# Two-sequence macaron block on eight cores: the second sequence one tile behind, its weights from bf16 copies, one output block moved

## Chip, cores and metric

One Trainium2 chip, eight cores, the same program on each with other data: two of the sixteen sequences per core. The metric is the device time of the slowest core in microseconds, the median of several runs.

## The reference, cut to what matters

A layer of three residual parts on x of [16, 4096, 1024]: half a small feed-forward part (FFN), an attention-like part without a token by token product, and the same FFN again.

```
x = x + 0.5 * ffn(layernorm(x))
x = x + attn(layernorm(x))
x = x + 0.5 * ffn(layernorm(x))

ffn(x):  s = x @ Win + bin              # 1024 -> 64
         g = sum_h relu(s*W1 + b1)*W2   # 16 hidden values per channel
         return (g + b2) @ Wout + bout  # 64 -> 1024
attn(x): mixed_q = x @ Wq ; mixed_k = x @ Wk         # 1024 x 1024
         pooled_q = softmax over the sequence of (mixed_q @ Wqa) times mixed_q, by head
         pooled_k = the same of mixed_k * pooled_q with Wka
         return (pooled_k * mixed_q) @ Wt + mixed_q
```

Both poolings need the whole sequence before any token's output can be made. With them known, attention is one 1024 x 1024 matrix M on each token.

## The kernel before, in words

A sequence is 8 tiles of 512 tokens (`NT`, `TT`), a tile 4 blocks of 128. Work comes in stages, each engine's program written out by hand and tied by semaphores:

- **Stage A** (`phase_a`), the first sequence only: per tile, TensorE turns the tokens (`turn`, L586), projects them on `wa_s` (`project_tile`, L563), runs the first FFN, and corrects sums. The projections xy go to memory (`xy_store`, L357).
- **Stage B** (`phase_b`, once for each sequence si): a softmax over the sequence, a pooling of all tokens on TensorE (`pooled`, L667 and L677), a product with Wq (`project`, L693), with Wk transposed (L723), the key scores (`key_x` L701, `key_g` L708), a second softmax, pooling and product (with Wk), then the scaling of Wt by VectorE (L1238) and M in 24 pieces (L756, L778) into `m_s`.
- **Stage C** (`phase_c`), steps k of 4 blocks b. For k below 8 a block's *products* with M (L810, L813, L823) give x2, written over x by VectorE (`x2`, L1275). The second FFN of tile k-1 runs beside (input L544, eight hidden pairs L1002 on VectorE, sums L554 on TensorE), and the *outputs* of tile k-2 (TensorE L832, VectorE `x3` L1356, then a store by SP, L401), one block late: `late(k, b)` puts a tile's last block in the next step's block 0.

In stage C of the first sequence the second sequence's stage A runs beside ("joined"). Tile t of it is projected in step t + lag (block 2, L563), its FFN runs in step t + lag + 1, and its correction (block 1, L571, L573) and inverse row (block 3, L858) in step t + lag + 2. `lag` is 2. So this stage has NT + lag + 2 = 12 steps, the last four without products; in the second sequence it has 11, the last three without.

**Where buffers come from.** Tokens of the second sequence, transposed, are loaded by POOL over `xT_s` of the same tile number (L425), when the first sequence's products of that tile are done. Tokens in plain order (`xN_s`, L420) go to the slot of the tile two before, half a tile at a time, when `x3` of that half is done; the first two go to slots 6 and 7, whose tokens SP has copied to `keep_s` (L392) at the end of stage B. ScalarE squares a new tile's tokens in step t + lag (`sq_x0`), after that step's second block and the correction's `inverse1` (L1426). Output blocks go through four slots of `ob_s`.

**Weights.** Wq, Wk transposed and Wk lie in memory as f32, and a DMA of POOL's queue turns them into bf16 as it loads. `r1_s` holds Wk transposed and then Wt, `r2_s` Wq and then a bf16 copy of centred Wq transposed (`wqc_d`, L387), `m_s` Wk until M is written. Before stage B of the second sequence POOL waits until the last outputs are stored and issues Wq, Wk transposed and Wk (L470 to L472). `r1_s`, `r2_s`, `keep_s` and `ob_s` share one buffer, `r_s` in the profile. In the first sequence POOL loads Wt (L477) once TensorE has used Wk transposed (semaphore `p_wk`).

**Order on the queues.** SP's program (`sync_program`) goes through its stores and loads in order, each behind its own wait; POOL's (`gpsimd_program`) likewise. On VectorE a step is: `moments(k-1)`, then per block `x2`, parts of `extras`, `scaled(k-1)` after `x2` of block 0, `x3`, hidden pairs, correction or projection.

## Time and profile before

| | |
|---|---|
| median of 3 runs | 811.44 us (811.39 to 813.01) |
| the profiled execution's own time | 814.78 us |
| its span, slowest core (6) | 813.2 us; the others 804.4 to 812.3 |
| TensorE busy | 633.9 us, 78% |
| VectorE, ScalarE, POOL busy | 453.2, 279.7, 38.6 us |
| stage A | to about 153 us |
| stage B, first sequence | to 252.8 us |
| stage C, first sequence | to 508.9 us, products until 452.3 us |
| stage B, second sequence | to 615 us |
| stage C, second sequence | to 813.2 us |

Times in rows are microseconds from the span's start. PE is TensorE, DVE VectorE, ACT ScalarE, SPq a DMA issued by SP. "x8" counts instructions. A bracket at a row's end is idle time of that engine just before it and what ended it; "issue" means that nothing in the profile ended it.

### The profile page before, as it was taken

To read this page: it belongs to the slowest core of one execution; us is meant where nothing else is said; L and a number is where in the kernel's file an instruction comes from. 1 tells how busy PE (TensorE), PEld (TensorE's weight loads), DVE (VectorE), ACT (ScalarE), POOL (GpSimd) and SP (SyncE) were. 2 spreads that over 40 slices of the span, in tenths; PEclk is the share of its full clock that TensorE was granted. 3 is DMA by queue.
4 is the path that set the end of the run, shared out by engine and by line. 5 is a ranking of instruction groups with operands and counts; after the bars stand their busy time and mean duration, and the time that the engine had idled before them with its cause. 6 is when DMAs were issued, how large, how long until landed. Compare 5 with 4: busy or idle time off the path is not lost.

```text
span 813.2 us, 18019 instructions; the slowest of 8 cores (804.4 to 813.2 us)
## 1 busy us (share of the span) xinstructions
PE 633.9 (78%) x6496; PEld 383.1 (47%) x6558; DVE 453.2 (56%) x1187; ACT 279.7 (34%) x559; POOL 38.6 (5%) x60
## 2 busy tenths in 40 slices
PE   1367776575899999999989674555899999999974
PEld 1355655374455445544445342554455444444441
DVE  3263667513413557776777775222423557777776
ACT  0873876300021235454545354000111233323320
POOL 1111000000001001000100001000000000000000
PEclk9977879555799999999999765555899999999996
DMA  8999991938515536777666846994000002222125
GB/s 234 150 182 196 171 166 30 119 56 181 73 32 155 112 59 141 171 189 181 134 143 169 175 167 130 164 171 156 1 1 2 7 33 111 85 111 110 79 104 233
DMA packets 39496, 99.32 MB, mean 122 GB/s; under 512 B 5292, under 2 KB 9644, under 8 KB 37744
## 3 DMA queue, kind: packets, MB, share of 16 engines
q0 software_dynamic: 18912, 45.01, 36.2%
q1 hardware_dynamic: 20496, 53.14, 18.6%
q8 instruction: 55, 0.90, 0.4%
q14 instruction: 33, 0.27, 0.1%
HBM read 102.76 MB, written 40.11 MB: 176 GB/s over the span
## 4 chain that ended last, share of the span: by engine, by line
PE 64%; DVE 14%; issue 11%; DMA 4%; ACT 4%; DVEq 1%; another core or an unknown queue 0%; SPq 0%; ACTq 0%
PE psum L810 24%; PE psum L778 6%; PE psum L813 4%; PE psum L563 3%; PE psum L677 3%; PE psum L823 3%; PE psum L832 3%; PE psum L554 3%; DVE hbuf_s L1002 2%; DMA r_s<-wqT_l 2%; DMA xy_d<-xy_s 2%; DVE r_s L1356 2%; PE psum L756 2%; PE psum L701 2%; PE psum L544 1%
## 5 line engine op out<-in xcount | busy, mean ns | idle before, releaser
L810 PE MATMUL psum<-m_s,xT_s 128*128 128x512 bf16 x985 | 260.8, 378 | 4.4 <-DVE r_s L1356 3.1
L1420 ACT ACTIVATE junk_s<-xN_s 128x1024 bf16<-128x1024 bf16 x120 | 126.8, 1057 | 174.5 <-DVE xN_s L1275 169.6
L810 PEld LDWEIGHTS psum<-m_s,xT_s 128*128 128x128 bf16 x1024 | 97.6, 97 | 119.2 <-issue 5.1
L1275 DVE SCALAR_TENSOR_TENSOR xN_s<-psum,stat_r,xN_s 128x512 bf16<-128x512 f32 x112 | 83.5, 748 | 95.3 <-PE psum L823 95.3
L813 PE MATMUL psum<-m_s,xT_s 128*128 128x130 bf16 x512 | 112.9, 221 | 1.4
L1002 DVE TENSOR_SCALAR hbuf_s<-sT_s,pairs_s,nb_s 128x512 bf16<-128x512 bf16 (+1 forms) x208 | 79.0, 442 | 1.9 <-PE psum L554 1.1
L1356 DVE TENSOR_TENSOR r_s<-psum,xN_s 128x512 f32<-128x512 f32 x112 | 71.3, 681 | 5.6 <-PE psum L832 3.2
L554 PE MATMUL psum<-hbuf_s,w2d_s 128*64 128x256 bf16 (+1 forms) x416 | 51.0, 351 | 11.6 <-DVE hbuf_s L1002 11.0
L813 PEld LDWEIGHTS psum<-m_s,xT_s 128*128 128x128 bf16 x512 | 49.4, 97 | 7.6
L778 PE MATMUL psum<-r_s 128*128 128x512 bf16 (+1 forms) x314 | 51.2, 321 | 0.4
L563 PE MATMUL psum<-wa_s,xT_s 128*128 128x146 bf16 (+1 forms) x512 | 44.3, 257 | 4.2 <-DVE xT_s L1015 2.3
L823 PE MATMUL psum<-mg_s,gte_s 128*128 128x512 bf16 x125 | 47.2, 378 | 0.0
L586 PE MATMUL psum<-eyeb_s,xN_s 128*128 128x128 bf16 x256 | 22.0, 252 | 31.6 <-ACT xT_s L1453 15.1
L563 PEld LDWEIGHTS psum<-wa_s,xT_s 128*128 128x128 bf16 x512 | 41.3, 114 | 10.0 <-issue 9.9
L832 PE MATMUL psum<-wx_s,gte_s 128*128 128x512 bf16 x118 | 40.8, 424 | 3.2 <-DVE r_s L1356 1.3
L1253 DVE CAST m_s<-psum 128x512 bf16<-128x512 f32 (+1 forms) x24 | 13.2, 558 | 51.2 <-PE psum L778 40.2
L1527 ACT ACTIVATE m_s<-psum 128x512 bf16<-128x512 f32 (+1 forms) x24 | 11.6, 491 | 84.7 <-PE psum L756 45.8
L554 PEld LDWEIGHTS psum<-hbuf_s,w2d_s 128*64 128x64 bf16 x416 | 23.6, 120 | 31.4 <-issue 29.1
L778 PEld LDWEIGHTS psum<-r_s 128*128 128x128 bf16 x320 | 26.4, 96 | 25.4 <-issue 0.6
L544 PE MATMUL psum<-eyeb_s,st_s 128*64 128x128 bf16 x256 | 14.6, 239 | 29.5 <-DVE st_s L1331 15.4
L1426 ACT ACTIVATE stat_t<-stat_t,small_s 128x4 f32<-128x4 f32 x48 | 14.2, 296 | 67.6 <-DVE stat_t L1033 34.8
L586 PEld LDWEIGHTS psum<-eyeb_s,xN_s 128*128 128x128 bf16 x256 | 18.7, 114 | 34.1 <-issue 33.7
(208 smaller groups left out, 772.4 us busy)
## 6 DMA issues: line engine op xcount, KB each, us to landing
out<-r_s SPq DMA_DIRECT2D x64, 512.0 KB, 2.9
xN_s<-xN POOLq DMA_DIRECT2D x8, 1024.0 KB, 21.5
xN_s<-xN POOLq DMA_DIRECT2D x16, 512.0 KB, 7.0
xT_s<-xT POOLq DMA_DIRECT2D x8, 1024.0 KB, 10.7
r_s<-wqT_l SPq DMA_DIRECT2D x1, 4096.0 KB, 18.5
r_s<-wq_l POOLq DMA_DIRECT2D x2, 2048.0 KB, 26.8
m_s<-wk_l POOLq DMA_DIRECT2D x2, 2048.0 KB, 23.4
r_s<-wkT_l POOLq DMA_DIRECT2D x2, 2048.0 KB, 27.1
```

Source lines behind the costliest of these rows:

```text
L554: mm = e.matmul(sums_out(f, v), w2d_s[:, u, :], h_out(f, u)[:, :, 256 * v:256 * v + 256], start=(u == 0), stop=(u == NP - 1))
L563: mm = e.matmul(out, xT_s[:, t, c, blk(b)], wa_s[:, c, 0:ncol], start=(c == 0), stop=(c == NCH - 1))
L586: mm = e.transpose(turned[b % 2][:, blk(c)], xn(0, 4 * t + b)[:, blk(c)], eyeb_s[:])
L778: mm = e.matmul(pb[u % 4][:, 0:cs.stop - cs.start], r2_s[:, j, blk(c)], r1_s[:, j, cs], start=(j == 0), stop=(j == NCH - 1))
L810: e.matmul(out[:], xT_s[:, k, c, blk(b)], m_s[:, c, half(v)], start=(c == 0), stop=False)
L813: e.matmul(ext, xT_s[:, k, c, blk(b)], m_s[:, c, D:ME], start=(c == 0), stop=False)
L823: e.matmul(out[:], gte_s[:, blk(4 * k + b)], mg_s[:, half(v)], start=False, stop=True).then_inc(S["p_mm"], 1)
L832: e.matmul(pb[2 * (i % 2) + v][:], gte_s[:, blk(4 * k + b)], wx_s[:, half(v)], start=True, stop=True).then_inc(S["p_o"], 1)
L1002: e.tensor_scalar(out=h_out(f, u), in0=h_in(f), scalar1=pairs_s[:, 0, u:u + 1], scalar2=nb1_s[:, u:u + 1], op0=ALU.mult, op1=ALU.max).then ...
L1275: e.scalar_tensor_tensor(out=x, in0=banks[:, v, :], scalar=stats["r1"][:, nb:nb + 1], in1=x, op0=ALU.mult, op1=ALU.add).then_inc(S["v_x2"], 1)
L1356: e.tensor_tensor(out=ob_s[:, slot, half(v)], in0=banks[:, v, :], in1=xn(si, nb, True)[:, half(v)], op=ALU.add).then_inc(S["v_x3"], 1)
L1420: e.activation(out=junk_s[:], in_=x, func=AF.Square, bias=0.0, scale=1.0, accum_out=stats[key][:, nb:nb + 1]).then_inc(S[name], 1)
```

## The change

The last step of stage C's first pass goes (`lag` 1, 11 steps). With it each part of the second sequence comes one step earlier: projections in steps 1 to 8, its FFN in 2 to 9, corrections in 3 to 10. Its transposed tile t now goes to slot (t-1) mod 8. Tile 7 of the first sequence is copied by SP to `keepT_s`, which takes two of the four output slots; the first pass stores through the other two. Tile 5's last output block is made in step 7 instead of step 8, in both passes. `scaled` moves in between the two halves of `x2`. Wq, Wk and Wk transposed are written to memory as bf16 in the first sequence ("park") by SP; the second sequence fetches these, Wk in step 8 and the others at the end of stage C, on SP. The first Wt load waits for all three parks.

```diff
+    keepT_s = r12_s[:, NCH * ME // 2:NCH * ME // 2 + NCH * TT // 2].bitcast(BF16)...
-    lag = 2
+    lag = 1
+    def xt(si, t, in_c=False):
+        if in_c and joined(si) and t == NT - 1:
+            return keepT_s
+        return xT_s[:, (t - si) % NT]
+    def ob_slot(si, n):
+        return 2 + n % 2 if joined(si) else n % 4
-        return NT + lag + 2 if joined(si) else NT + 3
+        return NT + max(lag + 2, 3) if joined(si) else NT + 3
-    def late(k, b):
-        return (k, b - 1) if b > 0 else (k - 1, 3)
+    def outs(k, b):
+        if (k, b) == (NT, 0):
+            return []
+        j, jb = (k - 2, b - 1) if b > 0 else (k - 3, 3)
+        blocks_out = [(j, jb), (j, 3)] if (k, b) == (NT - 1, 3) else [(j, jb)]
+        return [o for o in blocks_out if 0 <= o[0] < NT]
@@ sync_program
+        def park(n, dst, buf):
+            e.wait_ge(S[n], 16)
+            e.dma_start(out=dst.rearrange("c p n -> p c n"), in_=buf).then_inc(S["d_park"], 16)
         for t in range(NT):
             xy_store(0, t)
+            if t == NT - 2 and nseq > 1:
+                park("ld_wq", wqb_d, r2_s)
+                park("ld_wk", wkb_d, m_s[:, :, 0:D])
...
+        if nseq > 1:
+            park("ld_wkT", wkTb_d, r1_s[:, :, 0:D])
         for si in range(nseq):
...
             for k in range(2):
                 xy_load(si, k)
+            if si == 0 and nseq > 1:
+                e.wait_ge(S["d_park"], 48)
             if si > 0:
+                fetch("ld_r1b", wkTb_d, r1_s[:, :, 0:D])
+                for s in range(2, 4):
+                    e.wait_ge(S["d_ob%d" % s], 16 * 2 * NT * si)
+                fetch("ld_r2b", wqb_d, r2_s)
                 e.wait_ge(S["d_wtb"], 16)
                 e.wait_ge(S["p_wk"], si + 1)
...
             if joined(si):
                 e.wait_ge(S["p_m"], 24 * (si + 1))
+                e.dma_start(out=keepT_s, in_=xt(si, NT - 1)).then_inc(...)
@@ sync_program, stage C
+                    if b == 0 and joined(si) and k == NT:
+                        e.wait_ge(S["p_mm"], 8 * NT * (si + 1))
+                        fetch("ld_wkb", wkb_d, m_s[:, :, 0:D])
@@ gpsimd_program
+                e.wait_ge(S["d_keep%d" % KEEP], 16 * si)
+                xt_load(si, 0)
...
-                        if b == 0 and j + 2 < NT:
+                        if b == 0 and j + 3 < NT:
                             e.wait_ge(S["p_mm"], 8 * ((si - 1) * NT + j + 3))
-                            xt_load(si, j + 2)
+                            xt_load(si, j + 3)
...
-                for s in range(4):
-                    e.wait_ge(S["d_ob%d" % s], 16 * NT * si)
-                e.dma_start(out=r2_s, in_=wq_l).then_inc(S["ld_wq"], 16)
-                e.dma_start(out=r1_s[:, :, 0:D], in_=wkT_l).then_inc(S["ld_wkT"], 16)
-                e.dma_start(out=m_s[:, :, 0:D], in_=wk_l).then_inc(S["ld_wk"], 16)
             if si == 0:
                 e.wait_ge(S["p_wk"], 1)
+                if nseq > 1:
+                    e.wait_ge(S["d_park"], 48)
                 e.dma_start(out=r1_s[:, :, 0:D], in_=wt_l).then_inc(S["ld_wt"], 16)
@@ vector_program, stage C
                 for v in range(2):
+                    if v == 1 and between is not None:
+                        scaled(between)
                     e.wait_ge(S["p_mm"], 2 * n + 1 + v)
...
-                        x2(k, b)
+                        x2(k, b, k - 1 if b == 0 and k > 0 else None)
```

## Rows read from the trace of the kernel before

**Rows 1.** Windows (from:to, length, busy per engine, clock, DMA share, GB/s), steps 1 to 4:

```profile
271.10:291.40 20.30, 18.74 (x133) 9.86 (x134) 11.77 (x33) 5.67 (x11) 0.56 (x1) 1.00 0.31 59
291.40:315.35 23.95, 22.45 (x171) 12.53 (x174) 15.05 (x39) 11.32 (x21) 1.26 (x2) 1.00 0.51 112
315.35:340.08 24.73, 23.94 (x179) 12.91 (x180) 18.07 (x44) 12.51 (x24) 2.50 (x5) 1.00 0.78 175
340.08:367.82 27.74, 25.44 (x190) 13.40 (x192) 21.17 (x54) 13.98 (x29) 2.46 (x4) 1.00 0.72 166
```

**Rows 2.** Timeline of TensorE, step 7 and the last steps of the first stage C:

```profile
444.90 2.24 PE L563 MATMUL psum<-wa_s,xT_s 128*128 128x146 bf16 x32 [0.38 <-DVE r_s L1275]
...
487.21 1.05 PE L554 MATMUL psum<-hbuf_s,w2d_s 128*64 128x256 bf16 x8
...
499.67 1.39 PE L554 MATMUL psum<-hbuf_s,w2d_s 128*64 128x256 bf16 x8 [2.94 <-DVE hbuf_s L1002]
```

**Rows 3.** Waits of TensorE in the second stage B, 508 to 574 us:

```profile
PE psum L701 <- issue: 5.1, 2, 3.2
PE psum L708 <- issue: 4.2, 1, 4.2
PE psum L677 <- issue: 3.4, 2, 2.7
...
PE psum L693 <- issue: 1.3, 1, 1.3
```

**Rows 4.** Waits of TensorE in the first stage B, 153 to 212 us:

```profile
PE psum L701 <- issue: 4.3, 1, 4.3
...
PE psum L677 <- issue: 1.8, 1, 1.8
```

**Rows 5.** DMA issues: count, KB each, median us from issue to landing:

```profile
out<-r_s SPq DMA_DIRECT2D x64, 512.0 KB, 2.9
...
xN_s<-xN POOLq DMA_DIRECT2D x16, 512.0 KB, 7.0
...
r_s<-wqc_d SPq DMA_DIRECT2D x2, 2048.0 KB, 9.6
wqc_d<-m_s SPq DMA_DIRECT2D x1, 2048.0 KB, 23.5
...
r_s<-wt_l POOLq DMA_DIRECT2D x1, 2048.0 KB, 18.0
```

**Rows 6.** DMA issues of 142 to 166 us alone, same columns:

```profile
r_s<-wkT_l POOLq DMA_DIRECT2D x1, 2048.0 KB, 24.9
```

**Rows 7.** DMA issues of 528 to 552 us alone, same columns:

```profile
m_s<-wk_l POOLq DMA_DIRECT2D x1, 2048.0 KB, 21.1
r_s<-wtb_d SPq DMA_DIRECT2D x1, 2048.0 KB, 19.3
```

**Rows 8.** Timeline of POOL, first stage B:

```profile
142.24 1.00 POOL L449 DMA_DIRECT2D r_s<-wkT_l  x1 [41.98 <-DVE m_s L1123]
...
176.67 0.88 POOL L477 DMA_DIRECT2D r_s<-wt_l  x1 [33.44 <-PE psum L723]
```

**Rows 9.** Timeline of SP's queue, end of stage A and first stage B:

```profile
145.83 4.87 SPq L357 DMA_DIRECT2D xy_d<-xy_s  x2
```

**Rows 10.** Chain that ended last, first stage B: start us, us, what:

```profile
174.16 1.87 PE psum L723 x64
...
209.94 0.87 DVE r_s L1238
```

**Rows 11.** Timeline of POOL, step 7 of the first stage C:

```profile
433.65 0.70 POOL L420 DMA_DIRECT2D xN_s<-xN  x1 [9.19 <-DVE r_s L1356]
```

**Rows 12.** Timeline of ScalarE, the same step:

```profile
442.06 0.30 ACT L1426 ACTIVATE stat_t<-stat_t,small_s 128x4 f32<-128x4 f32 x1 [3.03 <-DVE stat_t L1033]
```

**Rows 13.** Timeline of VectorE, last steps of the second stage C:

```profile
787.88 1.28 DVE L1356 TENSOR_TENSOR r_s<-psum,xN_s 128x512 f32<-128x512 f32 x2
...
794.36 1.37 DVE L1002 TENSOR_SCALAR hbuf_s<-sT_s,pairs_s,nb_s 128x512 bf16<-128x512 bf16 x4
```

More of the change, by code:

```diff
@@ L174, in build_in @@
         names += ["ld_xN%d" % t, "ld_xT%d" % t]
-    names += ["d_keep%d" % i for i in range(KEEP)]
+    names += ["d_keep%d" % i for i in range(KEEP + 1)]
     names += ["d_xy%d" % i for i in range(5)]
@@ L212, in xn @@
         return xN_s[:, 4 * xn_slot(si, t) + b, :]
+    def xt(si, t, in_c=False):
+        if in_c and joined(si) and t == NT - 1:
+            return keepT_s
+        return xT_s[:, (t - si) % NT]
     def joined(si):
         return si + 1 < nseq
+    def ob_slot(si, n):
+        return 2 + n % 2 if joined(si) else n % 4
+    ob_no, ob_used = {}, [0] * 4
+    for n in range(4 * NT * nseq):
+        s = ob_slot(n // (4 * NT), n)
+        ob_no[n] = ob_used[s]
+        ob_used[s] += 1
     def n_steps(si):
-        return NT + lag + 2 if joined(si) else NT + 3
+        return NT + max(lag + 2, 3) if joined(si) else NT + 3
     def c_ffn(si, k):
@@ L298, in build_in @@
                     units[si].append(("m", k, b))
-                j, jb = late(k, b)
-                if 0 <= j - 2 < NT:
-                    units[si].append(("o", j - 2, jb))
+                for j, jb in outs(k, b):
+                    units[si].append(("o", j, jb))
                 if joined(si) and b == 1 and 0 <= k - lag - 2 < NT:
@@ L597, in project_next @@
                     e.wait_ge(S["ld_small"], 32)
-                project_tile(t, pb[0:2], NX if t < early else NA)
+                project_tile(0, t, pb[0:2], NX if t < early else NA)
             turn(0)
@@ L687, in project @@
             n = 2 * si + side
-            e.wait_ge(S["ld_wk" if side else "ld_wq"], 16 * (si + 1))
+            if si == 0:
+                e.wait_ge(S["ld_wk" if side else "ld_wq"], 16)
+            elif side == 0:
+                e.wait_ge(S["ld_r2b"], 32 * si)
+            else:
+                e.wait_ge(S["ld_wkb"], 16 * si)
             e.wait_ge(S["v_pxt"], n + 1)
@@ L718, in phase_b @@
             project(si, 0)
-            e.wait_ge(S["ld_wkT"], 16 * (si + 1))
+            if si == 0:
+                e.wait_ge(S["ld_wkT"], 16)
+            else:
+                e.wait_ge(S["ld_r1b"], 32 * si - 16)
             e.wait_ge(S["v_wka"], si + 1)
@@ L747, in phase_b @@
             project(si, 1)
-            e.wait_ge(S["ld_wqc"], 16 * (si + 1))
+            e.wait_ge(S["ld_r2b"], 16 + 32 * si)
+            if si == 0 and nseq > 1:
+                e.wait_ge(S["d_park"], 48)
             e.wait_ge(S["v_p"], si + 1)
@@ L800, in products @@
             q = si * NT + k
+            x = xt(si, k, True)
+            if b == 0 and joined(si) and k == NT - 1:
+                e.wait_ge(S["d_keep%d" % KEEP], 16 * (si + 1))
             for v in range(2):
@@ L875, in phase_c @@
                         ffn_sum(before, pieces(before)[2], NP)
-                    j, jb = late(k, b)
-                    if 0 <= j - 2 < NT:
-                        outputs(si, j - 2, jb)
+                    for j, jb in outs(k, b):
+                        outputs(si, j, jb)
                     if b == 1 and (si, "w", k - lag - 2, 0) in unit_no:
@@ L1233, in phase_b @@
             e.wait_ge(S["v_p"], si + 1)
-            e.wait_ge(S["ld_wtb" if si else "ld_wt"], 16 * max(si, 1))
+            if si == 0:
+                e.wait_ge(S["ld_wt"], 16)
+            else:
+                e.wait_ge(S["ld_r1b"], 32 * si)
             e.wait_ge(S["ld_y0"], 16 * si)
@@ L1264, in pair, with x2 @@
                 return psum[:, 2 * (i % 2):2 * (i % 2) + 2]
-            def x2(k, b):
+            def x2(k, b, between=None):
                 n = 4 * (si * NT + k) + b
@@ L1370, in phase_c @@
                     if k < NT:
-                        x2(k, b)
+                        x2(k, b, k - 1 if b == 0 and k > 0 else None)
                     if k < NT and b == 3:
                         extras(k, 1)
-                    if b == 0 and 0 <= k - 1 < NT:
+                    if b == 0 and k == NT:
                         scaled(k - 1)
-                    j, jb = late(k, b)
-                    if 0 <= j - 2 < NT:
-                        x3(j - 2, jb)
+                    for j, jb in outs(k, b):
+                        x3(j, jb)
                     if k < NT and b == 2:
```

55 lines of the change are left out of this document (31 added, 24 removed).

## The prediction

> **What bounds the kernel now.** I read the windows by stage first, then the waits of TensorE, then the queues. In stage C of the first sequence the steps with products are TensorE's: 18.74 of 20.30 us busy in step 1, 25.44 of 27.74 in step 4, at full granted clock [rows 1]. The reader is to see there how a step grows as parts of the second sequence join it. The four steps without products take 56.6 us (452.3 to 508.9 in the table of stages), and nothing is busy all through them: they are one chain per tile, VectorE's hidden pairs, TensorE's sums, ScalarE's values, then the correction. The sums of tile 6 end at 488.26 and those of tile 7 at 501.06 [rows 2], so one step of this tail is worth 12.8 us. In stage B of the second sequence TensorE idles 14.0 us for "issue" (5.1 + 4.2 + 3.4 + 1.3) [rows 3]; in the first sequence's it is 6.1 (4.3 + 1.8) [rows 4]. The work is the same; what differs is that POOL's casting loads of Wq, Wk transposed and Wk run through the second one. A wait that no semaphore ends, in stretches of hundreds of matmuls of 29 ns (64 in 1.87 us [rows 10]), looks like TensorE's own instruction blocks arriving late behind weight traffic. In stage C of the second sequence the products leave nothing else on the path.
>
> **The change, part by part.**
>
> *One tail step goes.* Minus 12.8 us [rows 2]. At its edges: the new step 9 has no projection (TensorE is free sooner), but the last output block of tile 7 now stands ahead of tile 7's values. I let these two cancel; each is at most some 1.5 us. The tail's own DMA cover is untouched.
>
> *The same work comes back in the product steps.* Nothing of the second sequence disappears except waiting. Step 1 gains a projection: 2.24 us of TensorE [rows 2], which is full there, so +2.2. Step 2 becomes like the old step 3: 24.73 against 23.95, +0.8. Step 3 becomes like the old step 4, with correction and inverse row: 27.74 against 24.73, +3.0 [rows 1]. Steps 4 to 7 hold what they held. Sum +6.0 us; bounds 4 (the gaps of these steps take some of it in) and 8.
>
> *Inputs that are now due a step earlier.* The second half of a tile's plain tokens is issued in step 7 at 433.65 [rows 11] and lands 7.0 us later by the median of its kind [rows 5], at 440.65. ScalarE's new first need of it is behind `inverse1`, at 442.06 [rows 12]. That is cover by 1.4 us, and ScalarE is about half busy (13.98 of 27.74) [rows 1], so a late tile costs ScalarE time, not the step: 0. If the cover is gone by more than some 5 us, `moments` is late next, and with it `x2` and the products. The transposed tile has a whole step more than it needs; the first one waits for a copy of 1 MB at the end of stage B and is needed some 30 us later: 0. The copy stands on SP ahead of the two keep copies, so POOL's first token loads start a few us later: hidden by step 0.
>
> *Two output slots instead of four.* `x3` now waits for the store two blocks back, two quarters of a step, 12 to 14 us with products [rows 1] and 6.4 in the tail [rows 2]; a store lands 2.9 us after issue at the median [rows 5]. 0, upper bound 3 if stores queued behind token loads come later.
>
> *Tile 5's last output block in step 7.* In the first pass it moves VectorE time of 1.3 us from a place where it filled part of a wait to one ahead of `moments`: +0.7. In the second pass, after the last products, the same: the block of 1.28 us [rows 13] goes ahead of the moments, and the hidden pairs that begin at 794.36 come later by it: +1.2 (bounds 0 and 1.3). `scaled` between the halves of `x2` stands in a wait for TensorE: 0, at best minus 1 where the FFN's chain decides.
>
> *Stage B of the second sequence.* Three casting loads leave it. Wk is there long before; Wk transposed and Wq come over SP as bf16, 9.6 us for 2 MB when little else runs (the fetch of wqc_d) [rows 5]. Issued just before this stage begins at 508.9, both are in 19.2 us later, at about 527. In the first sequence L723, whose product with Wq starts 3 us earlier, begins 21 us into the stage with 1.8 us of issue wait in that [rows 4, 10]; so here Wq is wanted some 16.5 us in, at 525.4: +1.5 (bounds 0, and 20 at the 19.3 us each of the fetch that shared the engines with a cast [rows 7]). Of the 14.0 us of issue waits I leave 2, because in the key scores only Wt's fetch is left to run, 9.6 us of them: minus 12.0 (bounds: minus 14.0, and 0). Together minus 10.5. The Trainium skill (Runtime: NRT & Kernel Launch, Instruction fetch mechanics) says that crossing a 16 KiB block of instructions is mostly hidden. By it these waits would be something else and this term would be +1.5 in place of minus 10.5; that 14.0 and 6.1 us go with the traffic speaks against it.
>
> *Stage B of the first sequence pays.* SP issues the parks of Wq and Wk, 4 MB, right behind 145.83 [rows 9], beside the load of Wk transposed (142.24 [rows 8], 24.9 us [rows 6]). No row shows such a store beside that cast. Nearest is the pair wtb_d and wk [rows 7]: there the cast took 21.1 us beside a 2 MB fetch, 3 more than the 18.0 of Wt's [rows 5]. So Wk transposed lands at about 170 instead of 167.1, TensorE wants it at 174.16 [rows 10]: no stall. The parks' rest and the third park then run alone, at 9.6 us for 2 MB, to about 185. Queued behind: POOL's Wt load, 176.67 now [rows 8], so 8 us later; it lands 18.0 us on [rows 5], at about 204, VectorE scales it from 209.94 [rows 10]: no stall, 6 us left. SP's xy loads and the wqc_d fetch move behind the third park at most; the fetch is needed with the scaled Wt. The cast now runs beside the second pooling, where blocks of instructions are fetched, and the time before has traffic too: +3.0, about one long wait and some small ones of [rows 4]. Bounds: 0; above, the rivals.
>
> *Sum.* Minus 12.8 + 6.0 + 0.7 = minus 6.1; minus 10.5; +3.0; +1.2: minus 12.4 us. The profiled execution took 814.78 us itself (span 813.2), 3.3 above the median of 811.44; it becomes 802.4, and the median 799.0.
>
> **The rivals.**
>
> *The parks take Wk transposed's turn.* If the DMA engines serve both queues alike, the 19.2 us of two parks are paid by the load: it lands at 186.3, TensorE waits 12.2 us at 174.16 instead of 0, and everything behind moves with it (Wt then has time). +12.2 in place of +3.0: 808.2. For it: in 142 to 166 us the load took 24.9 us where Wt's took 18.0, with only small stores beside it [rows 5, 6]. Against it: the pair of [rows 7]. The Trainium skill (DMA: Bandwidth & Descriptors, Queues, rings and completion order) has each engine go round its queues packet by packet, which is this rival. Chance 0.17.
>
> *The issue waits stay*, half to all of them, because SP's transfers hold up instruction blocks as POOL's do or because they have another cause. Then 804 to 809.5. For it: two 2 MB fetches still fill the first 19 us. Chance 0.10.
>
> *The parks are slow, and Wt is late: slower than before.* The one 2 MB store of bf16 that the trace has (to wqc_d) took 23.5 us [rows 5], though beside token loads. Three of these in a row from 146 end at 216; Wt, whose load waits for all three, lands at 234.3, and VectorE's scaling at 209.94 waits 24.4 us: +24.4 in place of +3.0, 820.4. It starts to cost when the third park lands after 191.9 (209.94 - 18.0), and the kernel is slower than before from 207.3 (15.4 more, the sum of the other terms). Chance 0.08.
>
> *The step is gone in name only*: tokens late beyond the slack or the two slots stretch the product steps by what the tail gave. Then stage C gives 0: 805. Against it the 1.4 us of cover and ScalarE's slack. Chance 0.03.
>
> **How the numbers follow.** The forecast has 0.62 and 799.0 us. A measurement of this kernel tells a change of about 0.2% (1.6 us) from none. The range: stage C's terms may be off by 3 and the two stages B by 5 together either way, which gives 794 at the low end; the high end takes in the issue waits, the gone-in-name case and the middle of the shared turn, 808.5. Outside are the slow parks and parts of the first rival. Faster by over 0.2%: the forecast, most of the shared turn, the waits and the last case, 0.87; within 0.2%: 0.04; slower: 0.09.
>
> **What the profile would show.** Right: 11 steps in the first stage C, steps 1, 2, 3 of about 22.5, 24.7 and 27.7 us, and some 44 us from the last product to the next stage B. Issue waits of the second stage B at 2 to 4 us, with a wait for Wq of 0 to 3 at L693. In the first stage B no wait of TensorE for Wk transposed and none of VectorE for Wt. At the end, hidden pairs a little over 1 us later after the last product. Wrong: a wait at L723 for the load (shared turn), one at L1238 for Wt (slow parks), issue waits above 7 us in the second stage B, product steps above 28.5 us, or gaps of VectorE before L1356 that a store ends.

## The result and the profile after

The changed kernel takes 799.7 us (median of 4 runs, 797.82 to 801.17); the kernel before took 811.41 beside it (4 runs). The ratio is 0.9849, 95% interval 0.9829 to 0.9869: by it minus 12.2 us, by the medians minus 11.7. Of some kernels an execution or two ran 2 to 6% longer, at a lower TensorE clock on the cores of one die or both; medians of all runs take them in, ratios leave them out. The profiled execution took 797.82 us, its span 796.3 (core 1, the slowest), 1.9 below its kernel's median, where that of before was 3.3 above; so the two profiles differ by 17.0 us, and 5 of these are the choice of executions.

The stages of both, and of all experiments, stand in one table: the median over the eight cores of one profiled execution each, in us. "B" is a stage B up to its first product for M (M itself takes 41.2 to 42.2 us in every run), "issue" TensorE's waits of over 0.4 us that nothing in the profile ended, "products" and "tail" the steps of the first stage C with and without products, "end" what follows the last product. Stage A is left out; it ends at times that differ by up to 4 us between these profiles, in unaltered kernels too. The metric is the slowest core, and the profile of before is 3.3 us above its median; so the table says where time goes, and a row's sum against before differs from the measured difference by up to 5 us (e2).

| kernel | B 1 (issue) | products 1 | tail | B 2 (issue) | products 2 | end |
|---|---|---|---|---|---|---|
| before | 57.4 (6.8) | 198.6 | 57.7 | 63.5 (13.1) | 170.9 | 27.5 |
| changed | 63.0 (12.0) | 202.6 | 46.6 | 56.4 (6.7) | 163.6 | 28.2 |
| changed, again | 65.6 (14.4) | 202.6 | 47.1 | 56.2 (6.2) | 163.6 | 28.5 |
| e1_between_only | 57.8 (7.2) | 196.0 | 57.6 | 63.2 (12.6) | 163.9 | 27.6 |
| e2_no_between | 61.5 (10.4) | 203.7 | 46.9 | 56.0 (6.0) | 170.9 | 28.2 |
| e3_weights_only | 63.7 (12.3) | 198.6 | 57.6 | 56.1 (5.7) | 170.9 | 27.8 |
| e4_stage_c_only | 58.2 (7.7) | 202.6 | 46.0 | 70.3 (16.1) | 163.6 | 27.4 |
| e5_wk_fetch_later | 63.3 (12.3) | 202.6 | 49.5 | 56.8 (7.3) | 163.6 | 28.2 |
| e6_parks_early | 56.2 (5.7) | 202.6 | 46.4 | 56.6 (6.9) | 163.6 | 27.8 |
| e7_no_weight_traffic | 56.1 (5.6) | 202.6 | 46.2 | 57.8 (0.0) | 163.8 | 27.2 |
| e10_combined | 58.0 (7.5) | 202.6 | 49.4 | 56.8 (7.3) | 163.6 | 26.2 |
| e12_early_no_memset | 57.5 (6.9) | 202.6 | 47.0 | 56.4 (6.7) | 163.6 | 27.8 |
| e8_block_first_pass_only | 62.4 (11.4) | 202.6 | 46.9 | 56.5 (6.9) | 163.6 | 26.9 |
| e11_best | 57.1 (6.8) | 202.6 | 46.4 | 56.2 (6.9) | 163.6 | 26.3 |

The windows of steps 1 to 4 of the first stage C and of a step's length in the second, changed kernel, columns as in [rows 1]:

```profile
273.59:295.63 22.04, 21.67 (x170) 12.21 (x168) 12.97 (x35) 10.27 (x19) 0.55 (x1) 1.00 0.66 114
295.63:320.48 24.85, 23.76 (x181) 12.86 (x180) 16.44 (x42) 12.65 (x25) 1.80 (x3) 1.00 0.48 111
320.48:349.11 28.63, 26.10 (x198) 13.50 (x196) 22.55 (x59) 14.74 (x31) 2.48 (x4) 1.00 0.70 158
349.11:377.11 28.00, 26.04 (x197) 13.46 (x198) 21.39 (x55) 14.57 (x31) 2.45 (x4) 1.00 0.70 161
...
689.27:710.53 21.26, 21.26 (x145) 10.84 (x145) 16.54 (x41) 6.73 (x14) 0.00 (x0) 1.00 0.28 106
```

They run from a step's first product to the next step's. [rows 1] cuts elsewhere: it ends step 4 at 367.82, 1.96 us ahead of step 5's first product. Cut alike, the same four steps of the kernel before are:

```profile
270.40:291.33 20.93, 19.37 (x135) 10.13 (x135) 12.13 (x33) 5.67 (x11) 0.56 (x1) 1.00 0.30 58
291.33:315.74 24.41, 22.91 (x173) 12.76 (x175) 15.51 (x40) 11.32 (x21) 1.65 (x3) 1.00 0.51 113
315.74:340.66 24.92, 24.13 (x179) 12.96 (x180) 18.26 (x45) 12.65 (x25) 2.65 (x5) 1.00 0.79 175
340.66:369.78 29.12, 25.80 (x193) 13.53 (x196) 22.55 (x59) 14.74 (x31) 2.46 (x4) 1.00 0.67 155
```

Steps 1 to 3 grew much as the prediction has it (22.5, 24.7, 27.7), and step 4 became shorter. What the prediction has not is the last line of the changed kernel's windows: the step of the second stage C is full for TensorE, 21.26 of 21.26 us. It runs from one input of the FFN (L587) to the next; in the kernel before (L544):

```profile
703.96:726.21 22.25, 21.22 (x144) 10.86 (x146) 16.63 (x41) 6.73 (x14) 0.00 (x0) 1.00 0.27 102
```

The work is the same (21.22), the step 0.99 us longer. TensorE's waits in the second stage C (line waited for: us in all, times, longest) name it, and its timeline has it in this step; before:

```profile
PE psum L544 <- DVE st_s L1331: 6.1, 6, 1.3
...
703.96 0.41 PE L544 MATMUL psum<-eyeb_s,st_s 128*64 128x128 bf16 x8 [1.13 <-DVE st_s L1331]
```

and after, all there is:

```profile
PE psum L587 <- DVE st_s L1391: 0.4, 1, 0.4
```

VectorE's timeline at the start of a step shows why. Before, `scaled` (L1331) came behind the second half of `x2` (L1275), which itself waited for TensorE's product:

```profile
701.35 0.75 DVE L1275 SCALAR_TENSOR_TENSOR xN_s<-psum,stat_r,xN_s 128x512 bf16<-128x512 f32 x1
702.74 0.75 DVE L1275 SCALAR_TENSOR_TENSOR xN_s<-psum,stat_r,xN_s 128x512 bf16<-128x512 f32 x1 [0.64 <-PE psum L823]
703.40 0.41 DVE L1331 TENSOR_TENSOR st_s<-x2w_s,stat_r 128x256 bf16<-128x256 f32 x1
```

After, `scaled` (L1391) stands between the halves and is done while TensorE is still in the products:

```profile
687.64 0.75 DVE L1335 SCALAR_TENSOR_TENSOR xN_s<-psum,stat_r,xN_s 128x512 bf16<-128x512 f32 x1
688.61 0.43 DVE L1391 TENSOR_TENSOR st_s<-x2w_s,stat_r 128x256 bf16<-128x256 f32 x1 [0.23 <-ACT stat_r L1488]
689.03 0.75 DVE L1335 SCALAR_TENSOR_TENSOR xN_s<-psum,stat_r,xN_s 128x512 bf16<-128x512 f32 x1
```

The DMA issues of 135 to 215 us (columns as in [rows 5]) show the first stage B's new traffic:

```profile
r_s<-wkT_l POOLq DMA_DIRECT2D x1, 2048.0 KB, 27.6
wqb_d<-r_s SPq DMA_DIRECT2D x1, 2048.0 KB, 26.9
wkb_d<-m_s SPq DMA_DIRECT2D x1, 2048.0 KB, 32.2
wkTb_d<-r_s SPq DMA_DIRECT2D x1, 2048.0 KB, 17.2
r_s<-wt_l POOLq DMA_DIRECT2D x1, 2048.0 KB, 22.9
```

The load of Wk transposed took 2.7 us more than in [rows 6]; the two parks beside it took 26.9 and 32.2, not some 10. TensorE's timeline of the same stage shows where that hurts, in waits that nothing in the profile ends:

```profile
163.47 3.00 PE L720 MATMUL psum<-junk_s,xN_s 128*128 128x16 bf16 x106 [2.24 <-issue]
170.28 1.55 PE L741 MATMUL psum<-pxt_s,r_s 128*128 128x2 bf16 x52 [2.60 <-issue]
178.43 1.59 PE L749 MATMUL psum<-wkt_s,xT_s 128*128 128x16 bf16 x54 [2.77 <-issue]
...
203.46 2.36 PE L720 MATMUL psum<-junk_s,xN_s 128*128 128x16 bf16 x82 [2.90 <-issue]
209.75 0.91 PE L741 MATMUL psum<-pxt_s,m_s 128*128 128x2 bf16 x28 [2.08 <-issue]
```

Five waits of over 2 us where [rows 4] has one, and the two last lie beside the load of Wt and the fetch of wqc_d. The parks have moved the load of Wt there: it is issued at 183.60 [rows 8: 176.67], held until a store ended, as POOL's timeline says, and the fetch, issued at 187.67, took 21.8 us beside it:

```profile
183.60 0.87 POOL L520 DMA_DIRECT2D r_s<-wt_l  x1 [44.50 <-DMA wkTb_d<-r_s]
```

In the second stage B, TensorE's waits that answer to [rows 3] are these; of DMA there is none:

```profile
PE psum L720 <- issue: 3.7, 2, 2.5
...
PE psum L749 <- issue: 2.5, 1, 2.5
```

### The profile page after: what moved, and what is told of

It reads as the page before. It is cut to its first block, busy times and chain, and to the rows that moved or that the text cites. A ratio compares the mean times of both kernels' runs of the same rounds, so it can differ in the third digit from the quotient of the medians.

```text
span 796.3 us, 18036 instructions; the slowest of 8 cores (789.8 to 796.3 us)
## 1 busy us (share of the span) xinstructions
PE 631.9 (79%) x6542; PEld 376.0 (47%) x6542; DVE 450.7 (57%) x1179; ACT 279.7 (35%) x559; POOL 35.8 (4%) x57
## 3 DMA queue, kind: packets, MB, share of 16 engines
q0 software_dynamic: 16688, 38.71, 32.2%
## 4 chain that ended last, share of the span: by engine, by line
PE 63%; DVE 15%; issue 10%; DMA 5%; ACT 4%; DVEq 1%; SPq 0%; ACTq 0%; POOL 0%; POOLq 0%
PE psum L866 25%; PE psum L831 6%; PE psum L720 4%; PE psum L869 3%; PE psum L606 3%; PE psum L597 3%; PE psum L879 3%; PE psum L888 3%; DVE r_s L1416 2%; DMA r_s<-wqT_l 2%; DVE hbuf_s L1057 2%; DMA xy_d<-xy_s 2%; PE psum L749 2%; PE psum L809 1%; PE psum L587 1%
## 5 line engine op out<-in xcount | busy, mean ns | idle before, releaser
L866 PE MATMUL psum<-m_s,xT_s 128*128 128x512 bf16 x960 | 251.4, 378 | 3.3 <-DVE r_s L1416 3.1
L866 PEld LDWEIGHTS psum<-m_s,xT_s 128*128 128x128 bf16 x960 | 91.5, 97 | 111.8 <-issue 4.9
L869 PE MATMUL psum<-m_s,xT_s 128*128 128x130 bf16 x480 | 105.9, 221 | 0.0
L1057 DVE TENSOR_SCALAR hbuf_s<-sT_s,pairs_s,nb_s 128x512 bf16<-128x512 bf16 (+1 forms) x200 | 76.5, 445 | 1.2 <-ACT sT_s L1495 0.8
L597 PE MATMUL psum<-hbuf_s,w2d_s 128*64 128x256 bf16 (+1 forms) x400 | 48.3, 335 | 11.9 <-DVE hbuf_s L1057 11.2
L869 PEld LDWEIGHTS psum<-m_s,xT_s 128*128 128x128 bf16 x480 | 46.3, 97 | 7.1
L888 PE MATMUL psum<-wx_s,gte_s 128*128 128x512 bf16 x128 | 42.7, 418 | 2.1 <-DVE r_s L1416 1.3
L606 PE MATMUL psum<-wa_s,xT_s 128*128 128x146 bf16 (+1 forms) x512 | 40.8, 245 | 3.6 <-DVE xT_s L1070 2.3
L606 PEld LDWEIGHTS psum<-wa_s,xT_s 128*128 128x128 bf16 x512 | 38.0, 108 | 8.8 <-issue 8.7
L1485 ACT ACTIVATE stat_t<-stat_t,small_s 128x4 f32<-128x4 f32 x48 | 14.2, 296 | 63.2 <-DVE stat_t L1088 30.9
L720 PE MATMUL psum<-junk_s,xN_s 128*128 128x16 bf16 x1024 | 29.2, 174 | 8.8 <-issue 8.8
L597 PEld LDWEIGHTS psum<-hbuf_s,w2d_s 128*64 128x64 bf16 x400 | 21.4, 113 | 31.2 <-issue 28.9
## 6 DMA issues: line engine op xcount, KB each, us to landing
xT_s<-xT POOLq DMA_DIRECT2D x8, 1024.0 KB, 11.4
r_s<-wqT_l SPq DMA_DIRECT2D x1, 4096.0 KB, 18.6
```

What stands on the lines that cost most here:

```text
L597: mm = e.matmul(sums_out(f, v), w2d_s[:, u, :], h_out(f, u)[:, :, 256 * v:256 * v + 256], start=(u == 0), stop=(u == NP - 1))
L606: mm = e.matmul(out, xt(si, t)[:, c, blk(b)], wa_s[:, c, 0:ncol], start=(c == 0), stop=(c == NCH - 1))
L720: e.matmul(pb[0][:, c * H:(c + 1) * H], xn(si, nb)[:, blk(c)], er_s[:, nb, :], start=(c == 0 and nb == 0), stop=False, skip_group_check=True)
L866: e.matmul(out[:], x[:, c, blk(b)], m_s[:, c, half(v)], start=(c == 0), stop=False)
L869: e.matmul(ext, x[:, c, blk(b)], m_s[:, c, D:ME], start=(c == 0), stop=False)
L888: e.matmul(pb[2 * (i % 2) + v][:], gte_s[:, blk(4 * k + b)], wx_s[:, half(v)], start=True, stop=True).then_inc(S["p_o"], 1)
```

## The experiments

Ratios are to the kernel before on the same chip, with the 95% interval. An edit is to the changed kernel unless it says otherwise.

**e1_between_only**: the kernel before with nothing but `scaled` between the halves of `x2`.

```diff
-                        x2(k, b)
+                        x2(k, b, k - 1 if b == 0 and k > 0 else None)
...
-                    if b == 0 and 0 <= k - 1 < NT:
+                    if b == 0 and k == NT:
                         scaled(k - 1)
```

> The kernel before, with only one edit: scaled moves between the two halves of x2. My theory now: in the product steps TensorE idled about 1.1 us a step at the FFN's input (L544 behind VectorE's L1331), and this edit takes the wait away; seven such steps in each stage C, less the joined ones that have other waits: 8 to 10 us faster, 802 to 803. The prediction's own term (0, at best minus 1) would give 810.5 to 811.5, and the 7.3 us that the second stage C's products lost would come from something else.

Measured: 806.03 us, ratio 0.9883 (0.9858 to 0.9908), minus 9.5 us of 815.50. The products of the second stage C take 163.9 us in place of 170.9 and those of the first 196.0 in place of 198.6; the other stages stand. In the second stage C TensorE's waits for st_s shrink to one:

```profile
PE psum L544 <- DVE st_s L1333: 0.2, 1, 0.2
```

**e2_no_between**: the changed kernel with `scaled` put back behind `x2` (the edit of e1 undone).

> The changed kernel with scaled put back behind both halves of x2. Theory: the product steps of the second stage C are 22.3 us long again instead of 21.3, and the kernel is 8 to 10 us slower than the changed one, 808 to 810. Rival, that the second stage C gained from less traffic or from something earlier: 800.

Measured: 811.48 us, ratio 0.9963 (0.9942 to 0.9985), minus 3.0. Products of the second stage C 170.9 again, and the wait is back:

```profile
PE psum L587 <- DVE st_s L1391: 7.3, 7, 1.3
```

The two ratios multiply to 0.9846, where the whole change has 0.9849. So about three quarters of the gain is one line's move; the step taken out of the tail and the bf16 weights together give about a quarter. By its interval alone, e1 is three fifths to nine tenths of the gain.

**e3_weights_only**: the kernel before with the parks and fetches alone (`lag` 2, four output slots, `scaled` behind `x2`).

```diff
+            if t == NT - 2 and nseq > 1:
+                park("ld_wq", wqb_d, r2_s)
+                park("ld_wk", wkb_d, m_s[:, :, 0:D])
...
-                e.dma_start(out=r2_s, in_=wq_l).then_inc(S["ld_wq"], 16)
-                e.dma_start(out=r1_s[:, :, 0:D], in_=wkT_l).then_inc(S["ld_wkT"], 16)
-                e.dma_start(out=m_s[:, :, 0:D], in_=wk_l).then_inc(S["ld_wk"], 16)
```

> The kernel before with only the weights' part: parks in the first sequence, fetches in the second, all else as before (12 steps, four output slots). By the changed kernel's trace the first stage B pays 5.6 us and the second gains 7.1: minus 1 to minus 2, about 810. By the prediction's terms, +3.0 and minus 10.5, it would be minus 7.5: 804. If the fetch of Wk slows the tail's stores, the gain is nearer 0.

Measured: 816.24 us, ratio 1.0017 (0.9994 to 1.0040). The second stage B gets 7.4 us shorter and the first 6.3 longer, and the total can't be told from no change: by itself this part moves time from one stage to the other.

**e4_stage_c_only**: the changed kernel without parks and fetches; POOL loads the three f32 weights at the end of the first stage C, as before.

```diff
-                fetch("ld_r2b", wqb_d, r2_s)
...
+                e.dma_start(out=r2_s, in_=wq_l).then_inc(S["ld_wq"], 16)
+                e.dma_start(out=r1_s[:, :, 0:D], in_=wkT_l).then_inc(S["ld_wkT"], 16)
+                e.dma_start(out=m_s[:, :, 0:D], in_=wk_l).then_inc(S["ld_wk"], 16)
```

> The changed kernel with the weights as before: no parks, POOL's casting loads in the second stage B. The step taken out and scaled's new place stay. Theory: the first stage B is back at 57.4 us to its matrix M, the second at 63.5 or more (the loads start later before it than they did): 800 to 803. By the prediction's terms it would lose 7.5 us against the changed kernel: 807.

Measured: 809.37 us, ratio 0.9921 (0.9897 to 0.9946). Theory (800 to 803) and the prediction's terms (807) both expected less. It is 0.4% more than e1, which lacks the removed step: without the weights' part the step's removal doesn't pay, and seems to cost. The intervals of the two overlap, but the stages have the same sign, 2.1 us in sum. The tail is 11.7 us shorter, the products of the first pass 6.6 longer than e1's, and the second stage B 6.8 us longer than before (70.3). TensorE's waits there, core 4, begin with:

```profile
PE psum L755 <- DMA r_s<-wkT_l: 6.0, 1, 6.0
PE psum L733 <- issue: 5.9, 2, 4.4
```

The casting loads can start only when the last output has left its slot. POOL's timeline of that core, whose stage B begins at 503.9:

```profile
501.57 0.58 POOL L502 DMA_DIRECT2D r_s<-wq_l  x1 [2.30 <-DMA out<-r_s]
```

That is 2.3 us ahead, where the kernel before had 11.0 (497.85 and 508.9, core 6). A shorter tail takes away the time in which these loads ran unseen. With bf16 weights the same stage takes 56.0 (e2), 14 us less: here the weights are worth twice what they are alone.

**e5_wk_fetch_later**: Wk's fetch in step 9, not in step 8, where it runs beside the last tile's tokens.

```diff
-                    if b == 0 and joined(si) and k == NT:
+                    if b == 0 and joined(si) and k == NT + 1:
```

> The changed kernel with the fetch of Wk in step 9 of the first stage C instead of step 8. Theory: in step 8 it shares the DMA engines with the last tile's tokens (13.6 us to landing where 7.4 is the median) and with two stores that x3 waits for, as there are two output slots only; one step later nothing waits behind it: the tail 1 to 2 us shorter than the changed kernel's 46.6, the kernel 0.5 to 2 us faster. Rival, that the tail's chain hides all that: no change at all.

Measured: 806.13 us, ratio 0.9894 (0.9859 to 0.9930), and the tail 49.5 in place of 46.6. My theory fell. What SP's queue has behind the fetch are output stores, and with two slots `x3` waits for them. The wait for a store is in all eight cores, 3.6 to 5.4 us. VectorE's waits, core 2, 460 to 507 us, have:

```profile
DVE r_s L1416 <- DMA out<-r_s: 4.5, 1, 4.5
```

and SP's timeline: fetch at 488.06, store at 489.55; `x3` goes on at 500.50, and the store took 10.8 us, where the median is 2.7.

```profile
488.06 0.39 SPq L397 DMA_DIRECT2D m_s<-wkb_d  x1
489.55 0.33 SPq L442 DMA_DIRECT2D out<-r_s  x1
```

**e6_parks_early**: Wq and Wk are parked right behind the fifth tile's values (121.49 and 127.75 us in core 1), Wk transposed is copied to bf16 from memory by POOL's casting DMA in the first sequence, and no load waits for a third park.

```diff
-            if t == NT - 2 and nseq > 1:
+            if t == 4 and nseq > 1:
                 park("ld_wq", wqb_d, r2_s)
...
-        if nseq > 1:
-            park("ld_wkT", wkTb_d, r1_s[:, :, 0:D])
...
-                if nseq > 1:
-                    e.wait_ge(S["d_park"], 48)
                 e.dma_start(out=r1_s[:, :, 0:D], in_=wt_l).then_inc(S["ld_wt"], 16)
...
+                    e.dma_start(out=wkTb_d.rearrange("c p n -> p c n"), in_=wkT_l).then_inc(
+                        S["d_wtb"], 16)
```

> The changed kernel with Wq and Wk parked two tiles earlier in stage A, where the trace shows idle DMA engines, and with Wk transposed copied from memory to memory by POOL in the stage of M, so that Wt's load waits for nothing. Theory: the first stage B costs more in the changed kernel because TensorE's instruction blocks arrive later beside the parks; with these gone its issue waits fall from 12 to 7 us, the stage from 63.0 to about 58: 4 to 5 us faster than the changed kernel. Rival, that the stage costs more because Wt comes later: then the issue waits stay near 12 and VectorE's wait for Wt goes. Second rival, that stage A pays in turn, as its own stores share the engines with the parks: no gain.

Measured: 796.15 us, ratio 0.9762 (0.9730 to 0.9794). The first stage B is back at 56.2 us with 5.7 of issue waits, core 1's of 150 to 208 us being:

```profile
PE psum L748 <- issue: 2.0, 1, 2.0
PE psum L719 <- issue: 1.8, 1, 1.8
```

Wq's and Wk's stores are as large as before the edit and cost nothing that shows where they are: stage B begins at 148.8 us, 149.0 in the changed kernel, and from 60 us to stage B TensorE has no issue wait of over 0.4 us in any core of either. By the ratios the kernel is 7.1 us faster than the changed one, by the table the stage 6.8 shorter, so stage A pays nothing of that size. Its DMA issues, 95 to 215 us:

```profile
wqb_d<-r_s SPq DMA_DIRECT2D x1, 2048.0 KB, 12.9
wkb_d<-m_s SPq DMA_DIRECT2D x1, 2048.0 KB, 22.2
r_s<-wkT_l POOLq DMA_DIRECT2D x1, 2048.0 KB, 30.0
r_s<-wt_l POOLq DMA_DIRECT2D x1, 2048.0 KB, 14.2
```

**e7_no_weight_traffic**: the second stage B without any load of a weight. It leaves out the weights of the second sequence: POOL fills `r1_s` and `r2_s` (Wk transposed and Wt, Wq and centred Wq) with zeros, `m_s` keeps the first sequence's M in place of Wk, and nothing is parked.

```diff
-                fetch("ld_r1b", wkTb_d, r1_s[:, :, 0:D])
-                fetch("ld_r2b", wqb_d, r2_s)
...
+                e.memset(r2_s, 0.0).then_inc(S["ld_r1b"], 1)
+                e.memset(r1_s[:, :, 0:D], 0.0).then_inc(S["ld_r1b"], 1)
```

> The changed kernel without the parks and without any weight transfer in the second stage B: POOL fills the buffers with zeros instead, so the second sequence is computed with zero weights (Wq, Wk transposed, Wt, centred Wq) and the matrix M of the first in place of Wk; all instructions of TensorE are the same. If TensorE's issue waits come from weight traffic, the second stage B has under 1.5 us of them (6.7 in the changed kernel) and the first about 7 as before the change. If they belong to the stream of small matmuls itself, about 6 stay in the second.

Measured: 792.31 us (one run), issue waits of the second stage B 0.0 us in five cores and 0.4 to 0.7 in three. The stage is not shorter for it (57.8), since the fill stops VectorE; its waits, core 1, begin with:

```profile
PE psum L693 <- DVE nd_s L1194: 10.5, 2, 9.1
```

These 9.1 us end by 509, and the stage's eight packets of TensorE's instructions (below) come after 512 with no wait at any of them. That speaks for the traffic as the cause. But time stood still for VectorE may have let instructions get ahead, so the 0.0 is not the traffic's alone for certain; e3 and e6, which have no such stop, carry the argument. What the stage would gain the run doesn't say.

**e10_combined**: e5 and e6, tile 5's last block moved in the first pass only, and POOL's fill of the last row of ones (L511) behind TensorE's last output in place of x3.

```diff
-        if (k, b) == (NT, 0):
+        if (k, b) == (NT, 0) and joined(si):
...
-        blocks_out = [(j, jb), (j, 3)] if (k, b) == (NT - 1, 3) else [(j, jb)]
+        blocks_out = [(j, jb), (j, 3)] if (k, b) == (NT - 1, 3) and joined(si) else [(j, jb)]
...
+                    if j == NT - 1:
+                        e.wait_ge(S["p_o"], 8 * NT * si)
                     if 0 <= j:
                         e.memset(gte_s[64:65, j * TT:(j + 1) * TT], 1.0).then_inc(S["g_one"], 1)
```

> The changed kernel with four edits at once: parks early and Wk transposed copied in the stage of M, the fetch of Wk a step later, tile 5's last output block moved in the first pass only, and POOL's memset that the last correction waits for put behind TensorE's last output instead of VectorE's. Theory: minus 5 in the first stage B, minus 1 to 2 in the tail, minus 1 to 2 at the last correction, minus 0.7 at the end: 7 to 9 us faster than the changed kernel. If the early parks only move the cost to stage A: 2 to 4.

Measured: 797.17 us, ratio 0.9779 (0.9748 to 0.9810). That is 5.7 us under the changed kernel by the ratios, where 7 to 9 were expected: the later fetch took its part back. Tail 49.4, as in e5; end 26.2. The fill was tried because TensorE's last correction waits for it in every core of the changed kernel; in TensorE's timeline of core 1:

```profile
501.48 0.22 PE L614 MATMUL psum<-wx_s,gte_s 65*128 65x146 bf16 x1 [1.99 <-POOL gte_s L511]
```

**e12_early_no_memset**: e6 with that edit of the fill alone.

> e6_parks_early with one thing more: the fill of the last tile's row of ones waits for TensorE's last output product and not for x3 of the last block. My theory: TensorE's last correction loses its wait of 1.8 to 2.0 us, steps without products 44.6 us in place of 46.4, the end stays at 28: ratio 0.974. Rival: another wait takes its place (the store that x3 waits for, as in e5_wk_fetch_later), the tail stays at 46.4 and the ratio at 0.976.

Measured: 793.97 us, ratio 0.9769 (0.9744 to 0.9795), which is e6's within the intervals; the tail is 47.0. The rival is right that another wait takes the place, though not the store it names. The wait is ScalarE's last values; core 1 of e12, waits of TensorE:

```profile
PE psum L616 <- ACT gte_s L1507: 1.6, 1, 1.6
```

A wait of 1.8 to 2.0 us in the profile was worth nothing that the tail shows (47.0, e6 has 46.4): two producers ended nearly together, and only the later one has a name there.

**e8_block_first_pass_only**: e10's first part alone.

> The changed kernel with tile 5's last output block moved in the first pass only; the second pass has it where the kernel before has it. My theory: the end after the last product is 26.2 to 27 us in place of 28.2 and nothing else moves: ratio 0.9825 to 0.984 beside the kernel before, where the changed kernel has 0.985. Rival: the move costs nothing and the 0.7 us of longer end in the changed kernel come from the projections' or hidden pairs' order; then the end stays at 28 and the time is that of the changed kernel.

Measured: 798.26 us, ratio 0.9822 (0.9801 to 0.9843). The end is 26.9 in place of 28.2 and 28.5. The times of this and of the changed kernel overlap, so the 1.3 to 1.6 us are shown by the stage and not by the total.

**e11_best**: e6, the fill's edit and the block in the first pass only.

> The changed kernel with the parks of Wq and Wk issued after the fifth tile's values instead of the seventh's and the copy of Wk transposed made by a casting DMA ahead of stage A's end (as in e6_parks_early), the last output blocks of tiles 5 moved in the first pass only, and POOL's zero-cost fill of the last tile's row of ones made once TensorE has done its last output, not after x3. Wk's fetch stays in step 8. My theory: first stage B to M 56 to 58 us (63.0 in the changed kernel), the steps without products 44.6 (46.6, the 1.8 to 2.0 us wait for the fill is gone and, unlike in e10_combined, no store stands behind the fetch), end 26.2 (28.2): ratio to the kernel before 0.972 to 0.974, some 789 to 793 us where the kernel before has 811 to 816. Rival: the wait for the fill only covered another wait, for the output slots or the stores; then the tail stays at 46.4 and the ratio is 0.974 to 0.976.

Measured: 792.46 us, ratio 0.9736 (0.9709 to 0.9762), the lowest of all. First stage B 57.1, end 26.3 as expected; the tail stays at 46.4, the rival's value. In VectorE's timeline the hidden pairs after the last product (765.80) start at

```profile
774.46 1.37 DVE L1059 TENSOR_SCALAR hbuf_s<-sT_s,pairs_s,nb_s 128x512 bf16<-128x512 bf16 x4
```

8.7 us behind it, as before (794.36 and 785.7); in the changed kernel, with the moved block ahead of them, they start 10.2 us behind (768.06):

```profile
778.27 1.37 DVE L1057 TENSOR_SCALAR hbuf_s<-sT_s,pairs_s,nb_s 128x512 bf16<-128x512 bf16 x4
```

**c1_changed_again**: the changed kernel, unaltered.

> The changed kernel itself once more, unaltered, beside the others of this call on one chip, so that they can be set against it directly. Both theories: ratio to the kernel before 0.985 (0.983 to 0.987), stages as in its first profile: first stage B to M 63, steps without products 46.6, second stage B to M 56.4, end 28.2.

Measured: 800.29 us, ratio 0.9840 (0.9809 to 0.9870). Only the first stage B is well off its first profile, 65.6 with 14.4 of issue waits: in its eight cores these waits run from 10.3 to 17.8, and the stage from 61.2 to 69.2. The first stage B is known to some 3 us from one profile, then; the stages C repeat to 0.5.

## Why the prediction was right in its total and wrong in its parts

799.0 us was forecast and 799.7 measured, well inside 794 to 808.5. Its terms against the table:

| term | predicted | measured |
|---|---|---|
| tail | -12.8 | -11.1 (again: -10.6) |
| products, first pass, with the moved block | +6.7 | +4.0 |
| second stage B | -10.5 | -7.1 (-7.3) |
| first stage B | +3.0 | +5.6 (+8.2) |
| `scaled`, products of the second pass | 0 | -7.3 |
| end | +1.2 | +0.7 (+1.0) |
| sum | -12.4 | -15.2 (-12.0) |

The agreement is luck, made of errors that cancel: 7.3 us that nobody forecast in the second pass stand against too much hoped of the tail and of the second stage B and too little feared of the first. The two profiles of the changed kernel have the sum at 2.8 us more than forecast and at 0.4 less.

*`scaled` between the halves of `x2`: the step that failed.* The prediction put it at "0, at best minus 1", for it "stands in a wait for TensorE". It does, on VectorE. But TensorE, which bounds every step of the second stage C, stood still behind it for about 1 us a step (0.9 to 1.3). The row was in the trace of before (6.1 us of waits in six steps), but the sentence "the products leave nothing else on the path" rests on no row of the second pass. e1 and e2 price it at minus 9.5 and, as the rest of the change leaves it, 1.14% (0.9963 less 0.9849), 9.3 us; of this 7.0 to 7.3 lie in the products of the second pass and 1.1 (e2) to 2.6 (e1) in those of the first.

*The tail.* A whole step went, as forecast, but its price was misread and the edges do not cancel. The two steps of this tail that have a projection take 17 us from one input (L544) to the next; the kernel before has 458.02 and

```profile
475.11 0.64 PE L544 MATMUL psum<-eyeb_s,st_s 128*64 128x128 bf16 x8 [3.82 <-DVE st_s L1342]
...
492.02 0.64 PE L544 MATMUL psum<-eyeb_s,st_s 128*64 128x128 bf16 x8 [2.91 <-DVE st_s L1342]
```

The 12.8 us are the distance to a sum in the next step, which has no projection and is shorter. So some 17 went, and the rest grew, by edges that the prediction had at 1.5 each: in the changed kernel (core 1) the one step with a projection takes 18.7 (466.38 to 485.12), and from there to the last correction it is 16.4 (to 501.48) in place of 11.7 (492.02 to 503.70), a step in which tile 7's outputs now stand too. The first input comes 1.3 later behind the products. That leaves 9.7 in these two cores and 11.1 in the median. The weights' transfers have 0.6 of it (e4, without them: 46.0). The wait of `x3` on its two slots, put at 0 with 3 as the upper bound and named as a sign against the forecast, shows in two of eight cores and so hardly in the median; in core 1 it is

```profile
480.88 1.29 DVE L1416 TENSOR_TENSOR r_s<-psum,r_s 128x512 f32<-128x512 f32 x2 [2.28 <-DMA out<-r_s]
```

*The product steps.* +4.0 with `scaled`'s 1.1 in it, so +5.1 against 6.7. Cut alike, step 1 grew by 1.11 (by 2.09 in e2, where `scaled` is back: the +2.2 was right), step 2 by 0.44 and step 3 by 3.71. But step 4, which was to hold what it held, lost 1.12, in e2 too (28.00). The first step with everything in it is longer than the one behind it, by 1.1 us before (step 4) and by 0.6 now (step 3); the prediction counted this as coming to step 3 and not as leaving step 4. The moved block's +0.7 doesn't show: steps 5 to 7 together lost 0.2. Step 3's 28.63 is above the 28.5 that the prediction gave as a sign against it, but so was the old step 4, 29.12, on which that limit was set by a window that ended too early. TensorE's waits in step 3 are 2.4 us in all, for VectorE (`x2`, `x3` and the second sequence's st_s), and none for a DMA.

*Tokens a step earlier.* 0 was right for steps 1 to 7. The last tile's second half ran beside Wk's fetch (13.6 us to land, 7.4 the median), and ScalarE waited for it in seven of eight cores, 0.2 to 1.5 us; core 1:

```profile
477.52 1.06 ACT L1479 ACTIVATE junk_s<-xN_s 128x1024 bf16<-128x1024 bf16 x1 [1.54 <-DMA xN_s<-xN]
```

So the cover of 1.4 us was there, and the fetch of Wk, of which the prediction says only that Wk "is there long before", used it up. e5 shows that the fetch's other place costs more.

*Second stage B.* Wq took 18.0 us and landed at 523.37, a microsecond before TensorE wanted it (524.33): the feared +1.5 was 0. The issue waits fell from 13.1 to 6.7 and not to 2: mis-sized, because I counted only the key scores' traffic. The two fetches before, 4 MB in 18.6 us, bring a wait of 2.5 us with them as well. The issue waits follow the traffic: 16.1 us with the casts right in the stage (e4), 13.1 with them begun ahead of it, 6.7 with bf16 fetches, 0.0 with none (e7).

That they are TensorE's own instructions coming late, which the prediction only supposed, the traces show. The DMA view has a queue for instructions. In the kernel before, the longest wait runs from 540.65 to 544.81; one packet of that queue starts in it, of 16 KB (the view rounds to 0.02 MB), at 542.30, and lands at 543.19. The DMA queues of 542.2 to 543.3 us, then TensorE's timeline:

```profile
q8 instruction: 1, 0.02, 5.0%
...
544.81 0.26 PE L708 MATMUL psum<-wgk_s,gte_s 65*128 65x16 bf16 x4 [4.16 <-issue]
```

TensorE goes on 1.6 us behind the landing. It is so for every one of the 727 issue waits of over 1 us in the stages B up to M, in all cores of the fourteen profiles: each ends 0.9 to 2.1 us behind the landing of such a packet, 1.4 in the middle. A moment picked at random in these stages lies 1.2 to 1.8 us behind one in about a tenth of cases, a wait's end in 97%. The packets don't take longer beside traffic (median 0.96 us in the kernel before, 1.02 in e7), they start late. Whether they stand in line behind the weights or are asked for late, the trace doesn't tell.

The Trainium skill (Runtime: NRT & Kernel Launch, Instruction fetch mechanics) has the crossing of a block "mostly hidden". That holds here where the traffic is away, 0.0 us; beside weight loads the measured 6.7 to 16.1 us decide against it.

*First stage B.* +3.0 was mis-sized as well: +5.6 and +8.2 in two profiles, nearly all of it issue waits (+5.2, +7.6), and e3 has +6.3. No load was late: Wt landed at 206.46, the scaling began at 211.64. It was the parks' own length that I had wrong. Priced at 9.6 us for 2 MB by the fetch in [rows 5], they took 26.9, 32.2 and 17.2, nearer to the store of 23.5 that I had left to the slow rival. So the stage has no quiet stretch: in the kernel before the DMA engines' busy share is 0.01 in 167.2 to 176.7 and in 200.3 to 212 us, in the changed kernel it stays at 0.67 to 1.09 until 209.5. e6 shows it from the other side: with the parks elsewhere the stage is at 56.2, 1.2 under the kernel before.

*The rivals.* "The parks take Wk transposed's turn" is out: the load lengthened by 2.7 us, not by 19, and no wait for it exists. The Trainium skill (DMA: Bandwidth & Descriptors, Queues, rings and completion order) has each DMA engine go round its queues by packets. The trace doesn't contradict that, but the time was paid by the parks and hardly by the cast. "Slow parks, Wt late" had the length of the parks nearly right and its consequence wrong: the third landed at 182.96, ahead of the 191.9 where that begins to cost. "The issue waits stay" was half true. "In name only" is out.

*What the prediction didn't ask.* Whether the parts lean on each other. The removed step without the new weights comes out 0.4% worse (e4 against e1), the new weights without it 0.2% (e3), each at or within the noise, and together they give 0.4% (e2), clear of it.

## What to carry to other kernels

In a stage whose bounding engine repeats one step, read that engine's waits by line over the whole stage before pricing an edit at nothing: 1 us in front of one small matmul, seven times over, was the largest part of this change. Price a store by a store beside like traffic and not by a load, and keep bulk transfers out of stages in which an engine runs through many short instructions: the same parks cost 5.6 us and more in stage B and nothing that shows in stage A (e6). When a wait has no name, look at the instruction queue in the DMA view. Where one part of a change shortens the time that hid a transfer and another removes the transfer, price them together.

## What was not expected of the hardware

TensorE's issue waits follow the DMA traffic beside it, in a stage of unchanged work, from 0.0 to 16.1 us in the second stage B, single ones up to 5.0 (e4). Each of over 1 us ends 0.9 to 2.1 us after a 16 KB packet of instructions has landed.

While POOL filled 128x8192 bf16 with zeros (e7), a 16x16 operation of VectorE took 6.48 us that takes 0.22 elsewhere. POOL's timeline, then VectorE's:

```profile
501.01 6.93 POOL L504 MEMSET r_s<- 128x8192 bf16 x1
```

```profile
501.48 6.48 DVE L1194 TENSOR_SCALAR nd_s<-eyef_s,sm_s 16x16 f32<-16x16 f32 x1
```

No semaphore ties the two. What they share wasn't tested here.

A 512 KB store issued 1.5 us behind a 2 MB fetch on the same queue landed 1.6 us behind it, after 10.8 us in place of 2.7 (e5).
